# Dynamic 3x3 convolution on one core: the input projection moved to 64x64 tiles, with new orders around it

## The chip, the cores and the metric

The kernel runs on one core of a Trainium2 chip. A time is the device time of one execution in microseconds (us). Engines are called by the profile's names: PE (matmuls), PEld (PE's weight loads), DVE (VectorE), ACT (ScalarE), POOL (GpSimd) and SP (which here issues every DMA).

## The reference

For each of 32 images (256 channels, 48x48 pixels, float32), with 64 inner channels:

```python
x_n = _gn(x)                                  # group norm, 32 groups of 8 channels
f = relu(einsum('oc,nchw->nohw', Wc, x_n) + bc)          # 256 -> 64 channels
gk1 = relu(mean(x_n, (2, 3)) @ Wc.T + bc)
g_kern = (gk1[:, :, None] * Wkk + bkk).reshape(N, Cm, 3, 3)
sk = relu(einsum('oc,nckl->nokl', Wc, block_max(x_n)) + bc)   # maxima of 3x3 blocks
dynW = relu(einsum('oj,ncjkl->nockl', Wck, stack([g_kern, sk], 2)) + bck)
y = conv3x3(f[n], dynW[n]) + b_ad             # each image has weights of its own
out = x + einsum('oc,nchw->nohw', Wf, y) + bf            # 64 -> 256 channels
```

## The kernel before

**Data.** An image lies in SBUF as X: two halves `t` of 128 channels, each in two row halves `h` of 24 rows. X is a ring of 7 images, loaded 5 ahead and overwritten in place by the result.

**Projection f.** The scaled weights `wcn_t` are made by DVE (L947) at the end of `normalise(n)`. `project_f(n)` (L1142) makes f in three chunks of 8 rows (384 pixels), last chunk first. A chunk is four matmuls that contract 128 channels into 64 outputs, `h` choosing the output partitions, into banks 2, 3 and 4. Chunk 2 carries 11 more columns, the features, from which DVE's `gains(n)` makes the inputs of POOL's `weight_sums(n)` (L492 to L497). ACT reads f out twice (`f_high` L660, `f_full` L666).

**Convolution.** f and the dynamic weights are split in float16 parts: `conv_main(term, n)` (L1065) has term 0 (high by high), 1 (high f, low weights) and 2 (low f, high weights), each 36 matmuls on four 64x64 tiles (row tile `q`, column tile `h`) over 480 columns, in banks 0 and 1. `conv_rest(n)` (L1116) does the four middle rows. POOL makes the low parts: `f_low` (L507) and `weights_low` (L519). ACT copies the main result to Y (`y_main_out`, L558), DVE adds up the rest (`y_rest_out`, L926).

**Output.** `product(n, k, ...)` (L1177) makes unit k of six: half `t`, one of three pieces (480, 480 or 192 columns), on four 64x64 tiles, into two banks. DVE adds bias and X to it in place (`leave`, L815). In most images unit 3 is instead read out by ACT (L547) and added by POOL (L472); these are the `aided` units.

**Statistics.** ACT makes channel means (L581) and sums of squares (L568), DVE maxima (L891, L904). `group_sums(n)` (L1289) adds them over groups on PE; DVE makes `variance`, `negate_mean` and, after ACT's square root (`deviation`, L633), `normalise`.

**Order.** Every engine has a list written out by hand, in steps i = 1 to 30. PE's for step i from 3 on:

```python
conv_main(0, i); unit(0, i - 1); group_sums(i + 1); unit(1, i - 1)
conv_main(1, i); project_f(i + 1); conv_main(2, i); conv_rest(i)
unit(2, i - 1); unit(3, i - 1); unit(4, i - 1); unit(5, i - 1)
```

## Time and profile before

| | |
|---|---|
| median of 3 runs | 516.79 us (516.51 to 518.01) |
| the profiled execution | 518.17 us, of which the profile's span is 516.5 us |
| busy share of the span | PE 96%, ACT 87%, DVE 78%, POOL 67% |
| mean busy share of the 16 DMA engines in queue 1 | 80.1% |

A row of instructions tells its start in the span, its time, the engine, the source line and the shapes. A matmul of float32 appears as two records. Instructions of one engine overlap a little, so the distance between starts is the time that one takes from its successor.

### The profile page before, as it was taken

How to read it: one execution, taken by the hardware profiler on the slowest of the kernel's cores; microseconds unless marked ns; L12 is line 12 of the kernel's file. 1: busy time of each engine (PE TensorE's matmuls, PEld its weight loads, DVE VectorE, ACT ScalarE, POOL GpSimd, SP SyncE). 2: the span in 40 equal slices, each digit the busy share in tenths (PEclk: the TensorE clock that was granted, in tenths of full speed). 3: DMA queues.
4: the chain of work that ended last, by engine and by line, in shares of the span. 5: the costliest groups of instructions: out<-in, count | busy, mean ns of one | idle time of the engine just before them, and what ended most of it. 6: DMA issues, size and time to landing. Idle time of an engine off the chain costs nothing.

```text
span 516.5 us, 18046 instructions
## 1 busy us (share of the span) xinstructions
PE 495.9 (96%) x7690; PEld 289.5 (56%) x7690; DVE 404.5 (78%) x654; ACT 448.8 (87%) x512; POOL 345.6 (67%) x231
## 2 busy tenths in 40 slices
PE   4898999999999999999999999999999999999993
PEld 2354656555665555566655555665555566555571
DVE  6779898788787878878888887787888778787554
ACT  5679999999999999999999999999999999997321
POOL 5133775676676767667676776777677667776743
PEclk9789999999999999999999999999999999999997
DMA  8955577998888889987988998888899988555477
GB/s 339 419 206 198 211 295 296 355 369 333 321 309 311 305 341 368 345 322 293 331 320 318 362 361 297 311 329 302 318 371 347 336 312 328 203 198 198 193 285 277
DMA packets 48863, 157.92 MB, mean 306 GB/s; under 512 B 4752, under 2 KB 15888, under 8 KB 48784
## 3 DMA queue, kind: packets, MB, share of 16 engines
q1 hardware_dynamic: 48784, 156.78, 80.1%
q8 instruction: 61, 1.00, 0.8%
q14 instruction: 18, 0.15, 0.1%
HBM read 75.94 MB, written 75.50 MB: 293 GB/s over the span
## 4 chain that ended last, share of the span: by engine, by line
PE 91%; DVE 3%; DMA 2%; ACT 2%; issue 1%; POOL 1%; DVEq 0%; SPq 0%
PE ps L1065 34%; PE ps L1142 25%; PE ps L1177 23%; PE ps L1116 7%; DMA stack<-f_lo 1%; PE ps L1078 1%; PE ps L1289 1%; DVE X L815 1%; DMA const<-consts 1%; DVE strips L871 1%; POOL f_lo L507 0%; ACT unused L568 0%; ACT f L666 0%; DVE feats L891 0%; ACT dyn_hi L687 0%
## 5 line engine op out<-in xcount | busy, mean ns | idle before, releaser
L815 DVE SCALAR_TENSOR_TENSOR X<-ps,out_bias,X 128x960 f32<-128x960 f32 (+1 forms) x162 | 157.1, 975 | 21.4 <-PE ps L1177 21.3
L1177 PE MATMUL ps<-Y,const 64*64 64x480 f32 (+1 forms) x1536 | 142.6, 487 | 0.6 <-DVE X L815 0.5
L1142 PE MATMUL ps<-X,wcn_t 128*64 128x384 f32 (+1 forms) x768 | 133.3, 497 | 0.8 <-DVE wcn_t L947 0.8
L568 ACT ACTIVATE unused<-X,neg_mean 128x2304 bf16<-128x2304 f32 x60 | 132.0, 2201 | 0.4 <-DVE neg_mean L958 0.4
L581 ACT ACTIVATE unused<-X 128x2304 bf16<-128x2304 f32 x60 | 126.6, 2110 | 0.0
L891 DVE TENSOR_REDUCE feats<-X 128x6 f32<-128x1536 f32 x64 | 109.3, 1744 | 0.0
L472 POOL TENSOR_TENSOR X<-X,lone 128x960 f32<-128x960 f32 x30 | 67.1, 2238 | 49.0 <-DVE wcn_t L947 41.8
L1142 PEld LDWEIGHTS ps<-X,wcn_t 128*64 128x64 f32 x768 | 52.9, 138 | 72.2 <-issue 68.9
L507 POOL TENSOR_TENSOR f_lo<-f,f_hi 128x1152 f16<-128x1152 f32 x32 | 71.2, 2224 | 22.1 <-ACT f L666 22.1
L1177 PEld LDWEIGHTS ps<-Y,const 64*64 64x64 f32 x1536 | 61.1, 133 | 21.1 <-DVE Y L926 11.1
L1065 PE MATMUL ps<-f_hi,dyn_hi 64*64 64x480 f16 x1152 | 68.5, 372 | 3.7 <-ACT dyn_hi L687 2.7
L519 POOL TENSOR_TENSOR dyn_lo<-dyn_b,dyn_hi 128x576 f16<-128x576 f32 x32 | 41.1, 1285 | 40.3 <-ACT dyn_hi L679 40.1
L1065 PE MATMUL ps<-f_hi,dyn_lo 64*64 64x480 f16 x1152 | 67.0, 368 | 0.1
L1065 PE MATMUL ps<-f_lo,dyn_hi 64*64 64x480 f16 x1152 | 67.0, 372 | 0.0
L1065 PEld LDWEIGHTS ps<-f_hi,dyn_hi 64*64 64x64 f16 x1152 | 48.7, 107 | 26.8 <-issue 13.6
L492 POOL TENSOR_TENSOR dyn_a<-const,pool_g 128x576 f32<-128x576 f32 x30 | 34.9, 1164 | 42.9 <-DVE pool_g L839 42.9
L904 DVE TENSOR_REDUCE feats<-X 128x3 f32<-128x768 f32 x64 | 60.2, 941 | 0.0
L1065 PEld LDWEIGHTS ps<-f_hi,dyn_lo 64*64 64x64 f16 x1152 | 45.9, 107 | 24.4 <-issue 13.3
L1065 PEld LDWEIGHTS ps<-f_lo,dyn_hi 64*64 64x64 f16 x1152 | 33.8, 107 | 35.9 <-issue 17.2
L660 ACT ACTIVATE f_hi<-ps,f_bias 128x1152 f16<-128x1152 f32 x32 | 38.5, 1204 | 9.1 <-PE ps L1142 8.2
L497 POOL TENSOR_TENSOR dyn_a<-dyn_a,const 128x576 f32<-128x576 f32 x30 | 42.7, 1423 | 2.4
L1116 PE MATMUL ps<-stack,dyn_hi 64*64 64x192 f16 x1152 | 43.7, 245 | 0.3 <-DMA stack<-f_lo 0.3
(99 smaller groups left out, 558.8 us busy)
## 6 DMA issues: line engine op xcount, KB each, us to landing
X<-x SPq DMA_DIRECT2D x63, 1152.0 KB, 7.8
out<-X SPq DMA_DIRECT2D x61, 1152.0 KB, 7.3
out<-X SPq DMA_DIRECT2D x6, 480.0 KB, 3.5
stack<-f_hi SPq DMA_DIRECT2D x64, 32.5 KB, 2.3
stack<-f_lo SPq DMA_DIRECT2D x64, 32.5 KB, 4.4
X<-x SPq DMA_DIRECT2D x2, 576.0 KB, 7.1
upper<-f_hi SPq DMA_DIRECT2D x32, 32.5 KB, 2.6
out<-X SPq DMA_DIRECT2D x3, 192.0 KB, 2.1
```

The lines of the kernel that those rows point to most:

```text
L472: nc.gpsimd.tensor_tensor(out, out, unit_lone(n, k), ALU.add).then_inc(added, 1)
L497: nc.gpsimd.tensor_tensor(dyn_a[:], dyn_a[:], b0, ALU.add).then_inc(dyn_step, 1)
L507: nc.gpsimd.tensor_tensor(f_lo[inner], f32[:], f_hi[inner], ALU.subtract) \
L568: nc.scalar.activation(unused[:, t], pixels(u, t), ACT.Square, scale=1.0 / SIDE, bias=neg_mean[:, n % 2, 1:2], accum_out=feats[:, (n + 1) ...
L581: nc.scalar.activation(unused[:, t], pixels(u, t), ACT.Identity, scale=1.0 / PIX, accum_out=feats[:, n % 2, t, MEAN:MEAN + 1]).then_inc(me ...
L815: nc.vector.scalar_tensor_tensor(out=out, in0=unit_psum(piece, bank), scalar=out_bias[:, t:t + 1], in1=out, op0=ALU.add, op1=ALU.add).then ...
L891: nc.vector.tensor_reduce(feats[:, n % 2, t, 0:4 * K].rearrange("p (k l) -> p k l", k=2)[:, :, 0:K], X[:, at:at + 2 * pitch].rearrange("p ...
L904: nc.vector.tensor_reduce(feats[:, n % 2, t, K:2 * K], X[:, at:at + 2 * pitch].rearrange("p (k f) -> p k f", k=2)[:, :, 0:rows] .rearrange ...
L1065: mm = nc.tensor.matmul(ps[CM * h:CM * (h + 1), CONV_BANKS[q], 0:MAIN], w[lanes, n % 2, tap, :], f[lanes, n % 2, r:r + MAIN_ROWS, LEFT - 1 ...
L1116: mm = nc.tensor.matmul(ps[CM * h:CM * (h + 1), rest_bank(n) + q, 0:REST], w[lanes, n % 2, taps[h], :], f[lanes, n % 2, r:r + REST_ROWS, L ...
L1142: mm = nc.tensor.matmul(ps[CM * h:CM * (h + 1), F_BANK + c, 0:width], wcn_t[:, n % 2, t, :], X[:, at:at + width], start=(t == 0), stop=(t ...
L1177: mm = nc.tensor.matmul(ps[rows, bank + q, col:col + width], wft[lanes, t, rows], Y[lanes, n % 2, at:at + width], start=True, stop=True)
```

## The change

`project_f` now contracts 64 channels at a time on four 64x64 tiles. The two row tiles may not add to the same bank at once, so each goes through the six (chunk, half) pairs in its own order (`F_TURNS`), and hands a bank to the other through the semaphores `handed`, which PE raises and PE waits for. It stands behind unit 0 in PE's step, from step 4 on. Steps 1 to 3 keep the old matmuls (`project_chunks`) in an order of their own. `group_sums(i + 2)` stands at the end of each step from 3 on; from step 4 on it is the only one there. All six units up to image 29 are read out by DVE, in other banks; ACT and POOL lose unit 3, DVE loses `wcn_t` (POOL's `projection` makes it), and the orders of DVE, ACT, POOL and SP are new. The last two images keep their units.

```diff
+F_TURNS = (((2, 0), (2, 1), (1, 0), (1, 1), (0, 0), (0, 1)),
+           ((1, 0), (0, 0), (0, 1), (2, 0), (2, 1), (1, 1)))
+F_BEGINS = ((0, 0), (1, 0), (1, 1))
+F_ENDS = ((1, 4), (0, 5), (1, 5))
+F_LEAVES = ((1, 0), (0, 1), (1, 2), (0, 3))
+F_ENTERS = {(0, 2): 1, (1, 3): 1, (0, 4): 2, (1, 5): 2}
...
+OUT_UNITS = ((0, 0, 6, 0), (0, 1, 6, 0), (1, 0, SHARED, SHARED_AT), (1, 1, 2, 0),
+             (0, 2, 6, 0), (1, 2, 6, REST))
+FIRST_UNITS = OUT_UNITS[:4] + ((0, 2, 2, 0), (1, 2, 2, REST))
+ORDER = (0, 1, 4, 5, 2, 3)
+TURN = 3
...
-            if n < UNAIDED or n == N - 3:
-                return ()
-            return {N - 2: PENULT_AIDED, N - 1: LAST_AIDED}.get(n, AIDED)
+            return {N - 2: PENULT_AIDED, N - 1: LAST_AIDED}.get(n, ())
...
             for i in range(N):
-                stack_rows(f_hi, 0, i + 1)
-                if i + AHEAD < N:
-                    load(i + AHEAD, 0)
-                    load(i + AHEAD, 1)
-                if i == N - 2:
-                    store(i - 1, 0)
-                    store(i - 1, 1)
-                stack_rows(f_lo, 1, i + 1)
-                if 0 < i < N - 2:
-                    store(i - 1, 0)
-                    store(i - 1, 1)
+                if i < N - 1:
+                    if inside(i - 2):
+                        store(i - 2, 1)
+                    if i + AHEAD < N:
+                        load(i + AHEAD, 0)
+                    stack_rows(f_hi, 0, i + 1)
+                    if i + AHEAD < N:
+                        load(i + AHEAD, 1)
+                    if inside(i - 1):
+                        store(i - 1, 0)
+                    stack_rows(f_lo, 1, i + 1)
+            store(N - 3, 1)
...
+            def projection(n):
+                if TURN + 1 < n < N:
+                    pool.wait_ge(norm_step, count(n, 3, NORM_STEPS))
+                    wait(pool, f_mm, n, -CHUNKS, CHUNKS)
+                    nc.gpsimd.tensor_scalar(wcn_t[:, n % 2], wct[:], norm[:, n % 2, 2:3], norm[:, n % 2, 4:5],
+                                            ALU.mult, ALU.mult).then_inc(wcn_ready, 1)
...
             for i in range(1, N):
-                add_x(3, i - 2)
                 weight_sums(i + 1)
+                f_low(i + 1)
                 weights_low(i + 1)
-                f_low(i + 1)
+                projection(i + 2)
...
             f_out(3)
+            y_main_out(2)
...
             for i in range(EARLY, N):
-                deviation(i + 1)
+                if i <= TURN:
+                    deviation(i + 1)
                 features(i + 1)
                 square_sum(0, i + 2)
                 square_sum(1, i + 2)
                 channel_mean(0, i + 3)
                 f_out(i + 1)
-                if i == N - 1:
-                    unit(3, i - 1)
-                y_main_out(i)
-                weights_high(i + 1)
-                if i < N - 1:
-                    unit(3, i - 1)
-                channel_mean(1, i + 3)
+                if i < TURN:
+                    y_main_out(i)
+                    weights_high(i + 1)
+                    channel_mean(1, i + 3)
+                else:
+                    channel_mean(1, i + 3)
+                    weights_high(i + 1)
+                    if i == N - 1:
+                        unit(3, i - 1)
+                    y_main_out(i)
+                    deviation(i + 2)
...
             variance(2)
             outer_maxima(1, 2)
-            for i in range(1, N - 1):
+            for i in range(1, TURN + 1):
+                if i < EARLY:
+                    unit(3, i - 2)
                 if i > 1:
                     middle_maxima(1, i + 1)
+                if i > 1:
                     variance(i + 1)
                 if i >= EARLY:
                     negate_mean(i + 2)
+                    unit(3, i - 2)
                 normalise(i + 1)
-                unit(1, i - 1)
                 middle_maxima(0, i + 2)
+                unit(0, i - 1)
                 gains(i + 1)
-                unit(0, i - 1)
                 outer_maxima(0, i + 2)
                 if i < EARLY:
                     negate_mean(i + 2)
+                unit(1, i - 1)
                 outer_maxima(1, i + 2)
-                y_rest_out(i)
-                if i in DVE_MAIN:
-                    y_main_out(i)
-                unit(2, i - 1)
-                unit(3, i - 1)
                 unit(4, i - 1)
                 unit(5, i - 1)
+                unit(2, i - 1)
+                if i == TURN:
+                    middle_maxima(1, i + 2)
+                    variance(i + 2)
+                    negate_mean(i + 3)
+                y_rest_out(i)
+                if i == TURN:
+                    normalise(i + 2)
+            for i in range(TURN + 1, N - 1):
+                unit(3, i - 2)
+                middle_maxima(0, i + 2)
+                unit(0, i - 1)
+                outer_maxima(0, i + 2)
+                gains(i + 1)
+                middle_maxima(1, i + 2)
+                unit(1, i - 1)
+                outer_maxima(1, i + 2)
+                unit(4, i - 1)
+                unit(5, i - 1)
+                unit(2, i - 1)
+                variance(i + 2)
+                negate_mean(i + 3)
+                y_rest_out(i)
+                normalise(i + 2)
+            unit(3, N - 3)
...
-                    wait_left(pe, n - 1, 0 if n < N - 1 else 2)
+                    wait_left(pe, n - 1, 2 if n == N - 1 else 1 if n <= TURN else 5)
...
             def project_f(n):
-                if inside(n):
-                    begin_f(n)
-                    for c in reversed(range(CHUNKS)):
-                        project_chunk(n, c)
+                u = n % RING
+                begin_f(n)
+                pe.wait_ge(feats_read, count(n, 1))
+                for k in range(len(F_TURNS[0])):
+                    for q, h in ((0, 0), (1, 1), (0, 1), (1, 0)):
+                        c, t = F_TURNS[q][k]
+                        if (q, k) in F_ENTERS:
+                            pe.wait_ge(handed[1 - q][h], count(n - TURN - 2, F_ENTERS[q, k], 2))
+                        lanes = slice(CM * q, CM * (q + 1))
+                        width = CPIX + FEATS if c == CHUNKS - 1 else CPIX
+                        at = half(u, t) + HPAD * h + CPIX * c
+                        mm = nc.tensor.matmul(ps[CM * h:CM * (h + 1), F_BANK + c, 0:width],
+                                              wcn_t[lanes, n % 2, t, :], X[lanes, at:at + width],
+                                              start=(q, k) in F_BEGINS, stop=(q, k) in F_ENDS)
+                        if (q, k) in F_LEAVES:
+                            mm.then_inc(handed[q][h], 1)
+                        if (q, k) in F_ENDS and h != q:
+                            mm.then_inc(f_mm, 1)
...
                 if k == 0:
                     pe.wait_ge(y_main, count(n, 1))
+                    pe.wait_ge(y_rest, count(n, 1))
                     if n == 0:
                         pe.wait_ge(out_weights, 1)
-                        pe.wait_ge(y_rest, 1)
+                if k == 1:
+                    wait_left(pe, n, 0)
+                if k == 4:
+                    if n < TURN:
+                        pe.wait_ge(f_evac, count(n + 2, 2, 2))
                     else:
-                        wait_left(pe, n - 1, 4)
-                if k == 1:
-                    pe.wait_ge(f_evac, count(n + 1, 2, 2))
-                    if n > 0:
-                        wait_left(pe, n - 1, 5)
+                        wait_left(pe, n, 1)
                 if k == 2:
-                    pe.wait_ge(f_evac, f_left)
+                    pe.wait_ge(f_evac, count(n + 2, 2, 2))
+                    pe.wait_ge(var_ready, count(n + 2, 1))
+                    pe.wait_ge(neg_ready, count(min(n + 3, N - 1), 1))
+                    pe.wait_ge(gains_ready, count(n + 2 - SUMS, 1))
                 if k == 3:
...
-                    pe.wait_ge(f_evac, f_left)
-                    pe.wait_ge(var_ready, count(min(n + 2, N - 1), 1))
-                    pe.wait_ge(neg_ready, count(min(n + 3, N - 1), 1))
-                    pe.wait_ge(gains_ready, count(min(n + 2, N - 1) - SUMS, 1))
-                if k == 4:
-                    pe.wait_ge(y_rest, count(n + 1, 1))
-                if k == 5:
-                    wait_left(pe, n, 2)
-                product(n, k, *OUT_UNITS[k])
+                    pe.wait_ge(f_evac, count(n + 2, 2, 2))
+                    if n < TURN:
+                        wait_left(pe, n, 5)
+                product(n, k, *units(n)[k])
...
             for i in range(1, N - 1):
                 conv_main(0, i)
-                unit(0, i - 1)
-                if i >= EARLY:
-                    group_sums(i + 1)
-                unit(1, i - 1)
-                if i < EARLY:
-                    group_squares(i + 1)
-                conv_main(1, i)
-                project_f(i + 1)
-                if i < EARLY:
-                    group_means(i + 2)
-                conv_main(2, i)
+                if i <= TURN:
+                    if i < EARLY:
+                        group_squares(i + 1)
+                    else:
+                        group_sums(i + 1)
+                    conv_main(1, i)
+                    unit(0, i - 1)
+                    project_chunks(i + 1)
+                    if i < EARLY:
+                        group_means(i + 2)
+                    unit(1, i - 1)
+                    conv_main(2, i)
+                    unit(4, i - 1)
+                    unit(5, i - 1)
+                    unit(2, i - 1)
+                else:
+                    unit(0, i - 1)
+                    project_f(i + 1)
+                    unit(1, i - 1)
+                    conv_main(1, i)
+                    unit(4, i - 1)
+                    unit(5, i - 1)
+                    unit(2, i - 1)
+                    conv_main(2, i)
                 conv_rest(i)
-                unit(2, i - 1)
+                if i > TURN:
+                    group_sums(i + 2)
                 unit(3, i - 1)
-                unit(4, i - 1)
-                unit(5, i - 1)
+                if i == TURN:
+                    group_sums(i + 2)
```

## Rows read from the trace of the kernel before

**Rows 1.** The page's first part: busy time, share of the span, instructions

```profile
PE   4898999999999999999999999999999999999993
...
DVE  6779898788787878878888887787888778787554
```

**Rows 2.** Timeline of PE, one step and the next one's start: start us, us, instruction

```profile
253.39 2.10 PE L1065 MATMUL ps<-f_hi,dyn_hi 64*64 64x480 f16 x36
255.26 1.04 PE L1177 MATMUL ps<-Y,const 64*64 64x480 f32 x8
256.07 0.29 PE L1289 MATMUL ps<-feats,const 64*64 64x4 f32 x4
256.18 1.04 PE L1177 MATMUL ps<-Y,const 64*64 64x480 f32 x8
257.01 2.08 PE L1065 MATMUL ps<-f_hi,dyn_lo 64*64 64x480 f16 x36
259.02 4.13 PE L1142 MATMUL ps<-X,wcn_t 128*64 128x395 f32 x24
263.08 2.07 PE L1065 MATMUL ps<-f_lo,dyn_hi 64*64 64x480 f16 x36
...
264.98 0.25 PE L1116 MATMUL ps<-stack,dyn_hi 64*64 64x192 f16 x1
...
268.37 2.10 PE L1065 MATMUL ps<-f_hi,dyn_hi 64*64 64x480 f16 x36
```

**Rows 3.** Timeline, PE's first weight loads of an f

```profile
244.04 0.20 PEld L1142 LDWEIGHTS ps<-X,wcn_t 128*64 128x64 f32 x4 [0.39 <-issue]
```

**Rows 4.** Timeline of DVE in the same step

```profile
256.43 0.22 DVE L932 TENSOR_SCALAR norm<-ps 128x1 f32<-128x1 f32 x1 [0.66 <-PE ps L1289]
...
256.92 0.16 DVE L940 RECIPROCAL norm<-norm 128x1 f32<-128x1 f32 x1
...
260.62 0.22 DVE L832 TENSOR_SCALAR f_bias<-ps,const 128x1 f32<-128x1 f32 x1 [0.67 <-PE ps L1142]
...
261.15 1.21 DVE L815 SCALAR_TENSOR_TENSOR X<-ps,out_bias,X 128x960 f32<-128x960 f32 x1
262.28 3.40 DVE L891 TENSOR_REDUCE feats<-X 128x6 f32<-128x1536 f32 x2
...
266.38 0.56 DVE L926 TENSOR_REDUCE Y<-ps 128x192 f32<-128x384 f32 x1 [0.70 <-PE ps L1116]
```

**Rows 5.** Timeline of POOL in the same step, the first and the last operation of the weight sums

```profile
261.31 1.16 POOL L492 TENSOR_TENSOR dyn_a<-const,pool_g 128x576 f32<-128x576 f32 x1 [1.04 <-DVE pool_g L839]
...
265.16 1.43 POOL L497 TENSOR_TENSOR dyn_a<-dyn_a,const 128x576 f32<-128x576 f32 x1
```

**Rows 6.** Timeline of ACT in the same step

```profile
259.21 2.20 ACT L568 ACTIVATE unused<-X,neg_mean 128x2304 bf16<-128x2304 f32 x1
...
261.41 2.11 ACT L581 ACTIVATE unused<-X 128x2304 bf16<-128x2304 f32 x1
...
263.52 1.20 ACT L660 ACTIVATE f_hi<-ps,f_bias 128x1152 f16<-128x1152 f32 x1
...
265.72 0.95 ACT L558 ACTIVATE Y<-ps 128x960 f32<-128x960 f32 x1
266.62 0.68 ACT L679 ACTIVATE dyn_hi<-dyn_a 128x576 f16<-128x576 f32 x1
...
267.79 1.04 ACT L547 ACTIVATE lone<-ps,out_bias 128x960 f32<-128x960 f32 x1
```

**Rows 7.** Timelines: ACT's square root in step 3, PE's starts of steps 4 and 31

```profile
76.89 0.20 ACT L633 ACTIVATE norm<-norm 128x1 f32<-128x1 f32 x1 [1.03 <-DVE norm L932]
...
88.57 2.10 PE L1065 MATMUL ps<-f_hi,dyn_hi 64*64 64x480 f16 x36
...
493.11 2.10 PE L1065 MATMUL ps<-f_hi,dyn_hi 64*64 64x480 f16 x36
```

**Rows 8.** Waits from 480 us to the end: waiter, releaser, us, times, longest

```profile
PE ps L1116 <- DMA stack<-f_lo: 0.3, 1, 0.3
```

More of the change, by code:

```diff
@@ L231, in build @@
         f_mm = sem("f_mm")
+        handed = [[sem(f"handed_{q}_{h}") for h in range(2)] for q in range(2)]
         f_evac = sem("f_evac")
@@ L297, in units, with order, made @@
         def units(n):
+            if n < TURN:
+                return FIRST_UNITS
             return {N - 2: PENULT_UNITS, N - 1: LAST_UNITS}.get(n, OUT_UNITS)
         def aided(n):
-            if n < UNAIDED or n == N - 3:
-                return ()
-            return {N - 2: PENULT_AIDED, N - 1: LAST_AIDED}.get(n, AIDED)
+            return {N - 2: PENULT_AIDED, N - 1: LAST_AIDED}.get(n, ())
+        def order(n):
+            return range(UNITS) if n >= N - 2 else ORDER
+        def made(n, k):
+            if n < N - 2 and k == 4:
+                k = 5
+            return count(n, order(n).index(k) + 1, UNITS)
         def direct(n):
-            order = ORDER if n < N - 2 else range(UNITS)
-            return tuple(k for k in order if k not in aided(n))
+            return tuple(k for k in order(n) if k not in aided(n))
         def results(n, k):
@@ L808, in weight_bounds, with leave @@
                 nc.vector.reciprocal(bnd[:, 13:14], bnd[:, 12:13]).then_inc(bounds_ready, 1)
-            def leave(n, k, t, piece, bank):
-                dve.wait_ge(out_mm, count(n, k + 1, UNITS))
+            def leave(n, k, t, piece, bank, col):
+                dve.wait_ge(out_mm, made(n, k))
                 if n == 0:
@@ L1170, in project_features, with product @@
                 mm.then_inc(feats_mm, 1)
-            def product(n, k, t, piece, bank):
+            def product(n, k, t, piece, bank, col):
                 at, width, _ = PIECES[piece]
-                col = unit_at(bank)
                 for q, h in ((0, 0), (1, 1), (0, 1), (1, 0)):
```

54 lines of the change are left out of this document (24 added, 30 removed).

## The prediction

> **What bounds the kernel now.** I read the page first: PE is busy for 96% of the span, DVE for 78% [rows 1]. Then PE's timeline of one steady step, with the starts of its parts subtracted [rows 2]. The step lasts 268.37 - 253.39 = 14.98 us, and no row in it has an idle time; (493.11 - 88.57) / 27 = 14.98 says the same of steps 4 to 30 [rows 7]. So a step costs what PE's instructions cost, and the reader should ask which part takes longer than its columns. The parts, by starts [rows 2]:
>
> - conv_main(0) 1.87, unit 0 0.81, group sums 0.11, unit 1 0.83
> - conv_main(1) **2.01**, f **4.06**, conv_main(2) 1.90
> - conv_rest and the four last units 3.39
>
> conv_main(0) and conv_main(1) are the same 36 matmuls over 480 columns. The one ahead of a unit takes 1.87, the one ahead of f 0.14 more. A unit pays 0.81 for four tiles of 480 columns, or 1.69 ns a column. The old f, two column tiles at a time over 2 x (384 + 384 + 395) columns for each, is 2326 columns deep: 3.93 at that price, 0.13 less than its 4.06. The load row, of the step before, shows where this goes: the first weights of f are loaded at 244.04, 14.98 before the 259.02 of its first matmul in the next step and so together with its own, after 0.39 us without a load [rows 3]. They are not loaded behind the convolution.
>
> The Trainium skill says so too (TensorEngine Tiling (Array Packing), Key Properties): a change of tiling mode drains the array. The trace agrees, with 0.14 + 0.13 us for one f. The page promises no gain from 64x64 tiles beyond that, as 64 rows at a time need twice the matmuls, four instead of two abreast.
>
> **The change, part by part** (times in us after a step's start):
>
> *f on 64x64 tiles.* Six turns, of which each tile has two with 395 columns: 2326 columns at 1.69 ns are 3.93. Everything in the step now has one shape, so conv_main(1), with a unit on either side, takes 1.87. Change in a step: -0.14 - 0.13 = **-0.27**; new step 14.71. Bounds: if conv_main(2) fell to 1.87 as well and f to 3.90, -0.33; if f kept 4.06, -0.14.
>
> *The eight hand-overs in f.* A tile enters a bank that the other row tile left two turns earlier, so one whole turn (384 columns, 0.65) lies between. The end of a product reaches another engine in 0.27: chunk 2 of the old f is 790 columns, 1.33, and DVE starts on it at 260.62, 1.60 after f's start [rows 2, 4]. So the waits are over before they are met: 0. Price from above: the old f has three increments and 0.13 beyond its columns, at most 0.04 for each, or 0.35 for eight. I take 0, as the idle time in front of the loads [rows 3] already explains the 0.13.
>
> The Trainium skill speaks against me here (TensorE: Matmul & The Clock Gate, The cost: per-tile semaphore tail): every increment adds about 26 ns, one after the other. By that page eight would cost 0.21 a step, an estimate, and the step would gain 0.06. No run here shows it yet.
>
> *The new order on PE.* conv_main(0) 1.87; unit 0 2.68; f 6.61; unit 1 7.43; conv_main(1) 9.30; units 4 and 5 (192 columns, 0.32 each) 9.95; unit 2 10.76; conv_main(2) 12.66; conv_rest 13.78 (the 3.39 less 1344 columns); group sums 13.89; unit 3 14.71. Now each wait that this order meets:
>
> - *f and its banks.* f needs banks 2 and 3, which unit 3 of two images back leaves. DVE sees the group sums 0.36 after their start [rows 2, 4], at 14.14; the root comes back 0.49 later, 14.63; y_rest (0.56) fills that until 14.95; the three small steps and unit 3 behind them begin by 15.6, and unit 3 takes 1.21 [rows 4]: 16.8, which is 2.1 in the next step. f starts at 2.68: spare 0.6. Before, this unit had been read out long ahead of f.
> - *wcn on POOL.* It needs the same small steps (15.6) and POOL's f_low and weights_low (12.2 + 3.5 = 15.7). The trace shows no such operation there; it is 128 elements a lane where L492 has 576 in 1.16 [rows 5]. Between 0.2 (in proportion) and 1.2, it ends by 16.9, 2.2 in the next step: hidden by at least 0.4.
> - *unit 4 after DVE's unit 1.* Unit 1 is read from 7.43 + 0.27 to 8.9; PE comes at 9.30: spare 0.4.
> - *conv_main(0) after Y.* The longest chain. Chunk 2 of f is ready after five turns (1942 columns, 3.28) and 0.27: 6.23. From there to POOL 0.69; the weight sums 265.16 + 1.43 - 261.31 = 5.28, end 12.20 [rows 4, 5]. ACT's high part and ReLU 1.17, Y 0.95 [rows 6]: 14.37. PE wants Y at 14.71: spare 0.3. It is now in front of nothing else, since unit 3's read (1.04) has left ACT.
> - *DVE's load.* One more unit (1.13 by starts), less wcn: from 78% to at most 86%. The two outer maxima (3.40) are apart now, so a unit waits less for them [rows 4].
> - *SP.* A load waits for a store and holds what stands behind it: the last of f_hi's, f_lo's rows. These are wanted by conv_rest, more than 10 us later. Loads run five images ahead. Cost 0.
>
> Steps 4 to 30: 27 x (-0.27) = **-7.3**. The last of them has no group sums: **-0.1**.
>
> *Steps 1 to 3* keep the old f. Their group sums come straight after conv_main(0), without two units ahead of them, so PE waits for ACT's squares; unit 1 falls behind f, 0.8 in step 1. The sum is best read at ACT in step 3: Y of image 2, once on DVE, now stands ahead of the squares (0.95 [rows 6], some 0.3 of it in idle time), so the root of 76.89 [rows 7] comes at 77.55. Behind it: features 0.3, two squares 4.4, a mean 2.1, f twice 2.2, another mean 2.1, high and ReLU 1.2, Y 0.95 [rows 6]: 13.3, so Y of image 3 is there at 90.9, where step 4 used to start at 88.57 [rows 7]: **+2.3**. Bounds: +0.8 (step 1's alone) and +5, if waits in all three add up.
>
> *The end.* f_lo of image 31 is made before its low weights and its rows go out before the last stores; conv_rest(31) waited 0.3 for them [rows 8]: **-0.3**; 0 if a store holds the queue instead.
>
> Sum: -7.3 - 0.1 + 2.3 - 0.3 = **-5.4 us**. The profiled execution took 518.17, with 1.7 outside its span of 516.5, and would take 512.8. It was 1.4 above the median, so the median goes from 516.79 to **511.4**.
>
> **Rivals.**
>
> *A, my forecast:* 508.8 (f 3.90, conv_main(2) 1.87: 27 x -0.06 = -1.6; the start 1 better) to 513.5.
>
> *B, the hand-overs cost.* Speaking for it: 8 new increments and 8 waits of PE for itself, none in the trace. Against: one whole turn of room, and the old 0.13 explained otherwise. At half of the bound, 0.17 a step, it costs 27 x 0.17 = 4.6: 516.0, no change to be measured; at the whole bound 9.5: 520.9. The price of the Trainium skill's page (above) would give 27 x 0.21 = 5.7 and so 517.1, an estimate from its figure.
>
> *C, the chain f, gains, POOL, ACT, Y becomes the bound (the other sign).* Place: conv_main(0) waits for Y. Spare 0.34. For it: POOL already hands its sums over at 266.59 and ACT starts at 266.62 [rows 5, 6], so that chain is tight today. Against: every row in it is measured, and f starts 3 us earlier in the step. If it is x late, steps 4 to 30 cost 27 x (x - 0.34) more; from x = 0.54 on the kernel is slower than before (27 x 0.20 = 5.4). At x = 0.8 it is 12.4: 523.8. DVE's units, 0.4 and 0.6 spare, would look the same.
>
> *D, the change doesn't do what it says:* the 0.27 belongs to float32 behind float16, not to the tile shape. Against: the units are float32 too and conv_main(0) is at 1.87. It would leave +1.9: 518.7.
>
> *E, the start costs 5:* 514.1, else as A.
>
> **How the numbers follow.** A 0.58, B 0.14, C 0.12, D 0.05, E 0.11. Predicted 511.4, as A's. A measurement of this kernel tells 0.3% (1.6 us) from no change. Faster: A, E and half of B, 0.76; same: the other half of B and some of D, 0.10; slower: C and the rest of D, 0.14. Range: below 508.5 one in ten; above, it takes in A, E and B up to 516.5, leaving C and D: 508.5 to 516.5.
>
> **What would show it.** In the profile after: a step of 14.7 by the starts of conv_main(0); conv_main(1) at 1.87 and f at 3.93 from its first matmul to unit 1's; PEld's loads of f ahead of its matmuls; step 4's start near 91. Rival B shows as an f of over 4.0 with all else right; C as idle time of PE ahead of conv_main(0), released by ACT's Y; a late DVE unit as idle time ahead of f or unit 4. My forecast is wrong if a step is above 14.85, or if step 4 starts after 94.

## The result, and the profile after

| | before | after |
|---|---|---|
| median | 516.46 us (515.76 to 518.11, 20 runs) | **514.65 us** (512.62 to 522.86, 20 runs) |
| ratio to before, 95% interval | | 0.9963 (0.9949 to 0.9977) |
| profiled execution, its span | 518.17, 516.5 | 516.37, 514.5 |

The change gains 1.8 us by the medians, and the same 1.8 us between the two profiled executions. I had forecast 5.4. The time lies in the range and the sign is right, but two thirds of the gain are missing, and there is something in the table that I hadn't thought of at all: before spreads over 2.4 us, after over 10.2. The longest run of after, 522.86, had a lower mean granted clock (0.979) and is left out of the ratio; the next one took 518.70, which still makes a spread of 6.1.

The page of the kernel after, rows of its first parts and of its last, answering to [rows 1]:

```profile
span 514.5 us, 19208 instructions
## 1 busy us (share of the span) xinstructions
PE 491.2 (95%) x8338; PEld 383.5 (75%) x8338; DVE 419.3 (82%) x653; ACT 428.2 (83%) x486; POOL 296.1 (58%) x231
...
q1 hardware_dynamic: 48784, 156.78, 86.1%
q8 instruction: 66, 1.08, 0.8%
...
out<-X SPq DMA_DIRECT2D x61, 1152.0 KB, 10.8
...
stack<-f_lo SPq DMA_DIRECT2D x64, 32.5 KB, 8.2
```

PE has 648 more records of matmuls, 24 in each of 27 steps, since f at 64x64 has 48 where it had 24, and as many more of weight loads. For these the queue that brings code (q8) has fetched 66 pieces of 16 KB, 61 before. The transfers carry the same bytes, but take longer: a store lands after 10.8 us (7.3 before), f_lo's rows after 8.2 (4.4 before).

**A clean step is what was forecast.** PE's timeline of one, answering to [rows 2]:

```profile
179.87 2.15 PE L1120 MATMUL ps<-f_hi,dyn_hi 64*64 64x480 f16 x36
181.74 1.08 PE L1252 MATMUL ps<-Y,const 64*64 64x480 f32 x8
182.55 4.18 PE L1220 MATMUL ps<-X,wcn_t 64*64 64x395 f32 x48
186.46 1.08 PE L1252 MATMUL ps<-Y,const 64*64 64x480 f32 x8
187.26 2.15 PE L1120 MATMUL ps<-f_hi,dyn_lo 64*64 64x480 f16 x36
189.13 1.73 PE L1252 MATMUL ps<-Y,const 64*64 64x192 f32 x24
190.59 2.15 PE L1120 MATMUL ps<-f_lo,dyn_hi 64*64 64x480 f16 x36
...
194.49 2.24 PE L1120 MATMUL ps<-f_hi,dyn_hi 64*64 64x480 f16 x36
```

By starts: f 186.46 - 182.55 = 3.91 (forecast 3.93, 4.06 before), conv_main(1) 189.13 - 187.26 = 1.87 (1.87; 2.01 before), the whole step 14.62 (14.71; 14.98 before). The rows of the other engines in this step are where the forecast put them too. PEld, DVE, POOL and ACT, answering to [rows 3 to 6]:

```profile
182.15 0.24 PEld L1220 LDWEIGHTS ps<-X,wcn_t 64*64 64x64 f32 x4 [0.16 <-issue]
```
```profile
180.72 1.21 DVE L850 SCALAR_TENSOR_TENSOR X<-ps,out_bias,X 128x960 f32<-128x960 f32 x1
...
186.16 0.22 DVE L867 TENSOR_SCALAR f_bias<-ps,const 128x1 f32<-128x1 f32 x1 [0.38 <-PE ps L1220]
```
```profile
180.91 0.45 POOL L536 TENSOR_SCALAR wcn_t<-const,norm 128x128 f32<-128x128 f32 x1
...
190.72 1.43 POOL L518 TENSOR_TENSOR dyn_a<-dyn_a,const 128x576 f32<-128x576 f32 x1
```
```profile
193.34 0.95 ACT L587 ACTIVATE Y<-ps 128x960 f32<-128x960 f32 x1
```

The first weights of f are now loaded 0.40 ahead of its first matmul, where they used to fall together with it. Unit 3 is read from 0.85 into the step (forecast 0.9), the gains follow at 6.29 (6.23), the weight sums end at 12.28 (12.20), Y is there at 14.42 (14.37), and POOL's wcn, which I could only bound between 0.2 and 1.2, takes 0.45.

**The start is longer.** PE's timeline of step 1, and a table by stretches of it (length, busy time of PE, PEld, DVE, ACT and POOL, the granted clock as a share of full speed, the DMA share, GB/s):

```profile
42.86 0.28 PE L1345 MATMUL ps<-feats,const 64*64 64x2 f32 x4 [1.54 <-ACT unused L597]
43.27 3.13 PE L1120 MATMUL ps<-f_hi,dyn_lo 64*64 64x480 f16 x36
46.18 1.62 PE L1252 MATMUL ps<-Y,const 64*64 64x480 f32 x8
47.73 4.13 PE L1194 MATMUL ps<-X,wcn_t 128*64 128x395 f32 x24
...
57.99 2.14 PE L1120 MATMUL ps<-f_hi,dyn_hi 64*64 64x480 f16 x36
```
```profile
40.50:43.00 2.50, 0.96 (x20) 0.37 (x12) 2.00 (x2) 2.31 (x3) 2.50 (x2) 1.00 0.76 168
43.00:47.70 4.70, 4.57 (x48) 1.81 (x46) 3.59 (x7) 4.25 (x5) 0.22 (x1) 0.64 1.02 388
47.70:57.90 10.20, 10.20 (x162) 6.66 (x162) 8.57 (x11) 7.86 (x9) 7.72 (x6) 1.00 0.27 70
```

PE waits 1.54 us for ACT's squares. The clock granted after that wait is 0.64 in the mean of the second stretch, so for a good part of it the lower level, 1.2 GHz; conv_main(1) takes 46.18 - 43.27 = 2.91 instead of 1.87, and a unit 1.55 instead of 0.81. That is 1.8 us, of which I had none. The clock doesn't always fall behind this wait: of the five traces that have it (after and kernels 1 to 4 below) it fell in four, and kernel 2 is the exception. Step 4's start answers to [rows 7], as does ACT's root:

```profile
77.47 0.20 ACT L662 ACTIVATE norm<-norm 128x1 f32<-128x1 f32 x1 [0.64 <-DVE norm L961]
```
```profile
90.87 2.07 PE L1120 MATMUL ps<-f_hi,dyn_hi 64*64 64x480 f16 x36 [0.42 <-ACT Y L587]
```

Both are on the forecast to 0.1 us (77.55 and 90.9), and PE waits for Y, as it said. But this is agreement by luck, since step 1 starts at 38.67 here and at 40.59 in the trace of before. From step 1 to step 4 it is 52.20 against 47.98: **+4.2**, not +2.3.

**Some steps are not clean.** Step 4 to step 31 last 491.73 - 90.87 = 400.86, or 14.85 each. Clean steps have 14.62 to 14.72, 14.67 in the mean, and 27 of them would be 396.1; 4.8 are lost. Before had no such steps: each has 14.98. Part of the loss shows in the chain of waits between 330 and 410 us:

```profile
327.03 11.23 DMA out<-X
...
343.48 0.60 SPq L413
...
344.12 10.83 DMA stack<-f_lo
...
355.09 1.38 PE ps L1171 x49
...
379.49 1.67 PE ps L1120 x31
381.16 0.82 issue
381.98 0.56 PE ps L1120 x5
...
387.76 0.47 issue
388.23 0.49 PE ps L1252
```

Two different things. At 355.09 PE had waited for the rows of f_lo, which took 10.83 us, behind a store that took 11.23. At 381.16 PE stopped in the middle of conv_main(1), after 31 of 36 matmuls, with nothing that releases it: the view calls that issue. The step with the first took 15.54. The second stands, with a third at 388.23, in a step of 16.61; these two steps are 2.8 us over clean ones together. The step behind them took 15.22, and two others 15.34 and 15.03. The remaining 0.4 us lies in steps that are a little longer than clean.

| profiled executions, us | before | after | difference | forecast |
|---|---|---|---|---|
| start of step 1 | 40.59 | 38.67 | -1.9 | 0 |
| steps 1 to 3 | 47.98 | 52.20 | +4.2 | +2.3 |
| steps 4 to 30 | 404.54 | 400.86 | -3.7 | -7.4 |
| from step 31 to the span's end | 23.36 | 22.74 | -0.6 | -0.3 |
| outside the span | 1.67 | 1.87 | +0.2 | 0 |
| sum | 518.17 | 516.37 | -1.8 | -5.4 |

The first line is chance: other executions of either kernel reach step 1 between 38.7 and 40.7. With step 1 at the same time, this one would have been no faster than before; but it also lost more in steps 4 to 30 than most of the traces below.

### The profile page after: what moved, and what is told of

It reads as the page before. It is cut to its first block, busy times and chain, and to the rows that moved or that the text cites. A ratio compares the mean times of both kernels' runs of the same rounds, so it can differ in the third digit from the quotient of the medians.

```text
span 514.5 us, 19208 instructions
## 1 busy us (share of the span) xinstructions
PE 491.2 (95%) x8338; PEld 383.5 (75%) x8338; DVE 419.3 (82%) x653; ACT 428.2 (83%) x486; POOL 296.1 (58%) x231
## 3 DMA queue, kind: packets, MB, share of 16 engines
q8 instruction: 66, 1.08, 0.8%
## 4 chain that ended last, share of the span: by engine, by line
PE 72%; DMA 7%; ACT 2%; SPq 1%; DVE 1%; issue 0%; DVEq 0%; ACTq 0%
PE ps L1120 27%; PE ps L1252 20%; PE ps L1220 18%; PE ps L1171 6%; DMA out<-X 5%; DMA stack<-f_lo 2%; ACT unused L610 1%; DVE X L850 1%; ACT unused L597 0%; SPq L413 0%; SPq L376 0%; SPq L418 0%; ACT f_hi L689 0%; DVEq L153 0%; ACT f L695 0%
## 5 line engine op out<-in xcount | busy, mean ns | idle before, releaser
L850 DVE SCALAR_TENSOR_TENSOR X<-ps,out_bias,X 128x960 f32<-128x960 f32 (+1 forms) x189 | 185.3, 1009 | 20.1 <-PE ps L1252 19.5
L1252 PE MATMUL ps<-Y,const 64*64 64x480 f32 (+1 forms) x1536 | 170.8, 488 | 0.5 <-issue 0.5
L513 POOL TENSOR_TENSOR dyn_a<-const,pool_g 128x576 f32<-128x576 f32 x30 | 34.9, 1164 | 169.7 <-DVE pool_g L874 169.7
L1220 PE MATMUL ps<-X,wcn_t 64*64 64x384 f32 (+1 forms) x1296 | 116.6, 486 | 0.0
L1220 PEld LDWEIGHTS ps<-X,wcn_t 64*64 64x64 f32 x1296 | 86.8, 133 | 23.8 <-issue 3.0
L1252 PEld LDWEIGHTS ps<-Y,const 64*64 64x64 f32 x1536 | 81.5, 134 | 9.0 <-issue 3.5
L1120 PE MATMUL ps<-f_hi,dyn_lo 64*64 64x480 f16 x1152 | 73.2, 373 | 1.0 <-issue 0.8
L1120 PEld LDWEIGHTS ps<-f_hi,dyn_lo 64*64 64x64 f16 x1152 | 56.9, 107 | 15.5 <-issue 4.0
L1120 PEld LDWEIGHTS ps<-f_lo,dyn_hi 64*64 64x64 f16 x1152 | 57.1, 107 | 14.3 <-issue 3.5
L1171 PEld LDWEIGHTS ps<-stack,dyn_hi 64*64 64x64 f16 x1152 | 46.4, 106 | 2.8 <-issue 2.2
L516 POOL TENSOR_TENSOR dyn_a<-dyn_a,dyn_b 128x576 f32<-128x576 f32 x30 | 42.6, 1420 | 2.4
## 6 DMA issues: line engine op xcount, KB each, us to landing
out<-X SPq DMA_DIRECT2D x61, 1152.0 KB, 10.8
```

What stands on the lines that cost most here:

```text
L516: nc.gpsimd.tensor_tensor(dyn_a[:], dyn_a[:], dyn_b[:], ALU.add).then_inc(dyn_step, 1)
L850: nc.vector.scalar_tensor_tensor(out=out, in0=unit_psum(piece, bank, col), scalar=out_bias[:, t:t + 1], in1=out, op0=ALU.add, op1=ALU.add) ...
L1120: mm = nc.tensor.matmul(ps[CM * h:CM * (h + 1), CONV_BANKS[q], 0:MAIN], w[lanes, n % 2, tap, :], f[lanes, n % 2, r:r + MAIN_ROWS, LEFT - 1 ...
L1171: mm = nc.tensor.matmul(ps[CM * h:CM * (h + 1), rest_bank(n) + q, 0:REST], w[lanes, n % 2, taps[h], :], f[lanes, n % 2, r:r + REST_ROWS, L ...
L1220: mm = nc.tensor.matmul(ps[CM * h:CM * (h + 1), F_BANK + c, 0:width], wcn_t[lanes, n % 2, t, :], X[lanes, at:at + width], start=(q, k) in ...
L1252: mm = nc.tensor.matmul(ps[rows, bank + q, col:col + width], wft[lanes, t, rows], Y[lanes, n % 2, at:at + width], start=True, stop=True)
```

## The experiments

Three theories of what is missing: **the transfers** (SP's new order makes rows late, and PE waits); **the code** (the doubled instructions of f make PE run out of instructions now and then); **the start** (the wait and the lower clock of step 1). Runs 4 and 5 are on the older question, whether f's shape is worth 0.27 a step. From here on a kernel goes by the number of its experiment.

**1. SP's order.** (e1_sp_order) f_hi's rows go ahead of the loads, the store between them:

```diff
                     if inside(i - 2):
                         store(i - 2, 1)
-                    if i + AHEAD < N:
-                        load(i + AHEAD, 0)
                     stack_rows(f_hi, 0, i + 1)
                     if i + AHEAD < N:
-                        load(i + AHEAD, 1)
+                        load(i + AHEAD, 0)
                     if inside(i - 1):
                         store(i - 1, 0)
+                    if i + AHEAD < N:
+                        load(i + AHEAD, 1)
                     stack_rows(f_lo, 1, i + 1)
```

> The changed kernel with one difference in SP's list: rows of f_hi first, then the first load, then the store of half 0, then the second load, so that each load comes as late as it can behind the store that it waits for. Transfers theory (SP waits for a store to land before a load, falls behind, and f_lo's rows come late): the excess of about 4.8 us in steps 4 to 30 over 27 steps of 14.67 goes mostly away, 510.5 to 512.5 us. Code theory (PE is short of instructions, since f now has twice as many): nothing changes, 514.6. VectorE theory (its fuller list is what is late now and then): 514.6 as well.

Measured: 515.82 us (12 runs), 0.9981 (0.9967 to 0.9996). Its profiled execution was the best of the twelve (514.22), without a wait for f_lo's rows, at 14.74 a step. The median is no better than after's. Late rows are a loss of some executions, not the main one.

**2. Loads four images ahead instead of five,** (e2_ahead4) so that a load doesn't wait for a store issued one step before.

```diff
-AHEAD = 5
+AHEAD = 4
```

> The changed kernel with loads 4 images ahead instead of 5, in the same ring of 7: a load then waits for a store that was issued a whole step earlier. Transfers theory: SP never waits for a landing, 511 to 513 us. Code and VectorE theories: 514.6 us.

Measured: 514.71 us (12 runs), 0.9965 (0.9950 to 0.9981): nothing again, but its highest is 517.09. In its trace no row waits for a transfer, and 27 steps take 399.01. What is left there is one stop at f:

```profile
302.66 3.10 PE L1220 MATMUL ps<-X,wcn_t 64*64 64x384 f32 x33 [1.14 <-issue]
```

The clock of step 1 wasn't lowered in this execution, and the step took 17.71, which is just what I had forecast for it (16.92 before + 0.8). PE's wait of 1.54 us is there as in after. From step 1 to step 4 it is 50.59: without the lowered clock the start costs 2.6 against before, not 4.2.

**3. Half of each store.** (e3_half_stores) 12 of the 24 rows of each row half are left unwritten, in all images up to 29.

```diff
-                sp.dma_start(od[n, :, t, :].rearrange("p (s f) -> p s f", s=2), pixels(n % RING, t)) \
+                sp.dma_start(od[n, :, t, :].rearrange("p (s f) -> p s f", s=2)[:, :, 0:HPIX // 2],
+                             pixels(n % RING, t)[:, :, 0:HPIX // 2]) \
```

> The changed kernel, storing only the first 12 of the 24 rows of each row half for all whole-half stores (images 0 to 29 and one half of image 30); the rest of the output is left out. It tells the compute order alone. Transfers theory: every steady step 14.6 to 14.7, no wait for rows of f_lo, 510 to 511.5 us. Code theory, if code loading is slow for a reason of its own: 514.6; if it is slow because the transfers fill the same engines, it goes away with them. VectorE theory: 514.6.

Measured: 514.40 us (6 runs), 0.9954 (0.9938 to 0.9970). The share of queue 1 between 200 and 400 us falls from 93.7% to 77.6%, the time hardly moves, and a stop of 0.30 at 302.54 is still there. The transfers are not the bound.

**4. The old f in the kernel after.** (e4_old_f) All else is new: orders, group sums, banks.

```diff
-            def project_f(n):
-                ...
+            project_f = project_chunks
```

> The changed kernel with the old matmuls of f (two tiles of 128x64) in the new order. Shape theory: f back to 4.06 and conv_main(1) or whichever stands ahead of f to its 0.14 more, a step of 14.93 to 14.98; with 27 steps +7.5 us less what the longer step gives the transfers back (up to 4.8): 517.5 to 522 us. Rival (the new order brought the gain, not the tile shape): near 514.6.

Measured: 522.32 us (6 runs), 1.0110 (1.0085 to 1.0134). Steps 4 to 30 take 405.01, 15.00 each; 61 pieces of code, no stop. This is the cleanest answer on the shape: f on 64x64 tiles is worth 15.00 - 14.67 = 0.33 a step, and all the rest of the change is worth nothing in a step (15.00 against 14.98) and costs 4.2 at the start (52.16 from step 1 to step 4). Its median is 5.6 us above that of before.

**5. The new f alone, in the kernel before.** (e5_f_alone) Its f must wait for unit 1 of two images back, which DVE reads.

```diff
             def project_f(n):
-                if inside(n):
-                    begin_f(n)
-                    for c in reversed(range(CHUNKS)):
-                        project_chunk(n, c)
+                u = n % RING
+                begin_f(n)
+                pe.wait_ge(feats_read, count(n, 1))
+                if inside(n - 2):
+                    wait_left(pe, n - 2, 1)
+                for k in range(len(F_TURNS[0])):
+                    ...
```

> The kernel before with f on four 64x64 tiles and nothing else (f also waits for unit 1 of two images back at its start). Shape theory: conv_main(1) and f lose 0.3 of the step, but chunk 2 of f is ready after five turns instead of two, 1.95 later, and POOL's sums and ACT's high weights, for which the next conv_main(0) waits, come that much later; they end 1.2 ahead of it now (high weights start at 266.62 and take 0.6, conv_main(0) starts at 268.37), so it waits 0.7 to 0.8 a step: a step of 15.4, in all about 10 us slower than before, 527. Rival (f alone brings the gain and the new orders nothing): 508 to 510.

Measured: 579.79 us (6 runs), 1.1212 (1.1181 to 1.1242), 17.09 a step. Slower was expected, by a sixth of that and by another wait, for Y behind the gains. Its chain of waits, one round of it:

```profile
256.30 3.53 PE ps L1174 x35
...
259.85 0.22 DVE f_bias L842
...
260.38 1.21 DVE X L825
261.59 3.32 DVE feats L901 x2
264.91 0.47 DVE Y L936
...
265.43 1.56 PE ps L1207 x16
...
273.38 3.53 PE ps L1174 x36
```

f, then DVE's list in its old order (a unit, two outer maxima, the rest of Y), then PE's units, then f again: a ring that goes through DVE, with 273.38 - 256.30 = 17.08 for one round. So the new orders are not worth time of their own, but are what makes the new f possible.

**6. The start.** (e6_start) Unit 0 goes ahead of the group squares in steps 1 to 3, so that PE works while ACT makes them.

```diff
                 if i <= TURN:
+                    unit(0, i - 1)
                     if i < EARLY:
                         group_squares(i + 1)
...
                     conv_main(1, i)
-                    unit(0, i - 1)
                     project_chunks(i + 1)
```

> The changed kernel with unit 0 ahead of the group sums in steps 1 to 3 (as before), so that PE has work while ACT makes the squares. Start theory (steps 1 to 3 cost 4.2 us instead of 2.3, of which 1.6 to 1.9 because PE waits and TensorE's clock is then granted at 1.2 GHz for conv_main(1) and unit 0 of step 1): no lower clock in step 1, step 1 at 17.7 instead of 19.3, and 0.8 off step 2: 512 to 513 us. Rival (the squares and y_main on ACT bound the start, not PE): step 4 starts where it did, 91 to 92, and the median stays at 514.6.

Measured: 514.46 us (8 runs, 511.41 to 516.43), 0.9936 (0.9911 to 0.9961). Step 1 takes 17.71 (19.32 in after), with the clock at full speed; step 2 gains 0.15 where 0.8 was expected. Steps 1 to 3 are 50.29, 1.9 less than in after. But kernel 2, which has after's order, took 17.71 for step 1 too. So 1.6 of the 1.9 is the clock, and the new place of unit 0 is worth 0.3 by itself. The profiled execution was the longest of the eight, and shows what a stop can set off. PE's timeline there, and the table by stretches:

```profile
196.62 3.00 PE L1120 MATMUL ps<-f_hi,dyn_hi 64*64 64x480 f16 x27 [2.06 <-issue]
```
```profile
193.80:196.60 2.80, 0.76 (x13) 0.28 (x5) 2.71 (x6) 2.80 (x4) 1.38 (x2) 1.00 0.96 273
196.60:200.10 3.50, 3.48 (x32) 1.90 (x36) 0.00 (x0) 3.50 (x3) 0.00 (x0) 0.51 1.03 415
200.10:205.00 4.90, 4.90 (x63) 3.89 (x59) 3.79 (x6) 0.49 (x3) 0.25 (x1) 1.00 0.80 271
```

PE has no instruction for 2.06 us, and then works for 3.5 us at a granted clock of 0.51, 1.2 GHz. This one step took 18.62, 3.9 us more than a clean one: the stop, and 1.8 us for the clock.

**7. More code in the kernel before,** (e7_before_more_code) two waits ahead of each matmul of f and of the units, on a semaphore that has long passed them; 1152 instructions more in all.

```diff
+                        pe.wait_ge(pads_zero, 3)
+                        pe.wait_ge(pads_zero, 2)
                         mm = nc.tensor.matmul(ps[CM * h:CM * (h + 1), F_BANK + c, 0:width],
```

> The kernel before with two waits, satisfied since the start, ahead of each matmul of f and of the units: 72 more for PE in a step. Code theory (PE's instructions come in 16 KB pieces on a DMA queue; the new f needs 5 more of them, and one that comes late stops PE in the middle of f): some 66 to 70 pieces instead of 61, and stops of PE with no releaser of 0.3 to 1.3 us behind pieces 10 us apart, 518 to 521 us. Rival (the stops come from the order of transfers in SP's new list): no stops, a step of 14.98, 516.5 us.

Measured: 536.28 us (5 runs), 1.0362 (1.0343 to 1.0382). 66 pieces, no stop over 0.3 us, 15.61 a step in the mean. The edit isn't what I took it for: the 36 instructions that it adds to a step, one for each matmul, are waits that are already met, and still cost (15.61 - 14.98) / 36 = 17 ns each. Twelve of them stand in f and cost nothing there (4.06 from f to conv_main(2), as before), so the 24 of the units pay. Steps that are longer in this way leave more time for the code, so the run is a weak test of the code theory. Time grew with the instructions: over the whole span the program goes through 35.9 in a us, hardly more than before (18046 / 516.5 = 34.9) and less than after (19208 / 514.5 = 37.3).

**8. Both: unit 0 first, and four images ahead.** (e8_start_ahead4)

> e6 with loads 4 images ahead. If start and transfers are two separate losses, 0.5 to 2 us below e6: 511 to 512.5. If the transfers cost nothing in most runs, as the run with 4 ahead alone (514.7) says, the same as e6.

Measured: 513.87 us (6 runs, 512.59 to 515.82), **0.9934** (0.9911 to 0.9958). It has the lowest ratio of the kernels that compute everything; its interval and after's still overlap. In its trace steps 1 to 3 take 50.30 and steps 4 to 30 398.70, with one stop:

```profile
300.48 3.10 PE L1220 MATMUL ps<-X,wcn_t 64*64 64x384 f32 x33 [0.95 <-issue]
```

**9. The kernel before once more.** (before_again)

> The kernel before, unchanged, for a second trace of it. If its first trace started late by chance, step 1 starts near 39.5 instead of 40.59 and step 4 near 87.5 instead of 88.57; steps of 14.98 and an end of 23.4 as before. Code theory: 61 pieces, no stop of PE without a releaser above 0.3 us in steps 4 to 30. Rival (such stops come in any kernel as often): one or two of them.

Measured: 517.06 us (one run). Each of its steps takes 14.98, 27 of them 404.48, and from step 1 to step 4 it is 47.97; step 1 starts at 39.97. 61 pieces, no stop, though its pieces come as much as 11.4 us apart.

**10. Less code,** (e9_less_code) in kernel 8: the products of conv_rest with the low part of the weights are left out, 36 instructions a step.

```diff
                 tiles = (
-                    high + [(dyn_lo, middle, (TAPS - 1 - tap, tap)) for tap in first[:-1]],
-                    [(dyn_lo, above, taps) for taps in zip(first, last)] + high,
+                    high,
+                    high,
                 )
```

> e8 with the low-weight products of conv_rest left out, 18 matmuls and 18 loads of a step, so that a step has as many PE instructions as before the change. The work left out is 5 of 14 turns of 192 columns, 0.4 us a step, 12.5 us in all. Code theory: 61 or 62 pieces, no stops, so another 1 to 2 us below that: 499.5 to 501 us, with little spread. Rival: e8's time less 12.5, 501.4 us, and stops as in e8.

Measured: 505.15 us (4 runs, 504.65 to 506.04), 0.9776 (0.9763 to 0.9789). 62 pieces, no stop, each step 14.48. Steps 4 to 30 take 390.99, 7.7 less than in kernel 8. The work left out accounts for 0.19 of a clean step (14.67 - 14.48; I had put it at 0.4), 5.1 in 27; the other 2.6 is what kernel 8 loses in steps that aren't clean (398.70 - 396.1).

**11. More code,** (e10_more_code) in kernel 8: two met waits ahead of each matmul of f and of each unit matmul of 480 columns, 1160 instructions.

> e8 with two satisfied waits ahead of each matmul of f and of the 480-column units, which adds some 40 instructions to a step. Code theory: 71 to 74 pieces, and several stops of PE without a releaser, each ending 1.2 to 1.5 us after a piece has landed; 518 to 530 us, of which the waits themselves cost less than 0.3 a step (8). Rival: no more stops than in e8, and only the waits' own cost, at most 522 us, the same in every step.

Measured: 532.22 us (6 runs, 526.72 to 538.01); the ratio, which leaves out the two longest runs, is 1.0257 (1.0220 to 1.0294). 71 pieces. A clean step is 14.87, 0.20 more than in after; that is 5.4 us, of the 17 that it is slower than kernel 8 by the ratios. The profiled execution, the longest of the six, has five stops, 8.7 us together. Two of them, and the table by stretches around the first of these:

```profile
295.78 1.11 PE L1257 MATMUL ps<-Y,const 64*64 64x480 f32 x2 [2.19 <-issue]
...
360.71 6.01 PE L1222 MATMUL ps<-X,wcn_t 64*64 64x395 f32 x48 [2.14 <-issue]
```
```profile
294.00:296.00 2.00, 0.22 (x2) 0.23 (x3) 0.00 (x0) 2.00 (x3) 0.00 (x0) 0.99 1.03 405
296.00:299.50 3.50, 3.50 (x22) 2.81 (x25) 1.77 (x2) 1.37 (x2) 0.00 (x0) 0.52 1.02 421
299.50:305.00 5.50, 5.50 (x85) 4.87 (x81) 4.19 (x7) 2.39 (x3) 2.34 (x3) 1.00 0.32 127
```

**12. Y of image 2 by VectorE,** (e11_start_dve) in kernel 8, as in the kernel before.

```diff
                 outer_maxima(1, i + 2)
+                if i == 2:
+                    y_main_out(i)
                 unit(4, i - 1)
```

> e8 with Y of image 2 read out by VectorE, as before the change, instead of ScalarE ahead of image 4's squares. Start theory: the root of step 3, and with it the ScalarE list that sets step 4's start, comes 0.65 to 0.9 earlier: step 4 starts 0.6 to 0.9 nearer to step 1 (50.3 in e8), 512.5 to 513.3 us. Rival (VectorE, with a unit more in that step, is now late itself): no change, 513.9.

Measured: 513.24 us (10 runs), 0.9945 (0.9923 to 0.9966). Steps 1 to 3 take 50.60 (50.30 in kernel 8): what ACT gives up there DVE has to do, and it is as late. The rest of the start's cost isn't got back by moving one piece of work. I put it down to the order of the group sums; no run shows that.

**Where the stops lie.** In the records of the code queue each piece has a start and an end. The transfers' view of after brackets the one ahead of the stop of 381.16; the columns are packets, MB and the share of 16 engines in the half microsecond from 379.5 on:

```profile
q8 instruction: 1, 0.02, 12.0%
```

This piece ends at 380.58; PE stopped at 381.16 and goes on at 381.98, 1.40 behind it. All stops of PE of 0.3 us or more without a releaser from step 4 on, in all traces but that of kernel 5 (where PE idles in each step), against the piece before:

| kernel | PE goes on | stop | the piece ended | PE goes on after it by |
|---|---|---|---|---|
| after | 381.98 | 0.82 | 380.58 | 1.40 |
| after | 388.23 | 0.47 | 386.79 | 1.44 |
| 2 | 302.66 | 1.14 | 301.30 | 1.36 |
| 3 | 302.54 | 0.30 | 301.29 | 1.25 |
| 6 | 196.62 | 2.06 | 195.25 | 1.37 |
| 8 | 300.48 | 0.95 | 299.11 | 1.37 |
| 11 | 232.22 | 1.99 | 230.71 | 1.51 |
| 11 | 295.78 | 2.19 | 294.50 | 1.28 |
| 11 | 360.71 | 2.14 | 359.09 | 1.62 |
| 11 | 410.63 | 0.76 | 409.21 | 1.42 |
| 11 | 425.93 | 1.66 | 424.71 | 1.22 |

Eleven of eleven end 1.2 to 1.6 us after a piece has landed, in any part of the step (a unit, f, either convolution), while pieces come some 8 us apart. They stand in kernels of 66 and 71 pieces; those with 61 or 62 have none (before twice, 4, 10). Kernels 1, 7 and 12 have 66 and none in their one trace, so 66 makes stops possible and not certain.

PE's own instructions can be counted in the traces, which says more than the pieces do. Take PE's matmuls, weight loads and waits together in the order of their starts: after has 16999 for its 66 pieces and kernel 11 18159 for 71, so a piece holds about 256. The first instruction behind each of the eleven stops has a number that is 193 to 196 above a multiple of 256. The wait for f_lo's rows at 355.09, which has a releaser, is 26 above one. So PE stops where a piece ends and goes on after the next has landed.

The same count tells how many instructions PE still has, up to the next such place, when a piece lands. The fewest from step 4 on, in every trace but that of kernel 5:

| no stop | | stops | |
|---|---|---|---|
| before, twice | 84, 76 | after | 5, 4 |
| 7 | 54 | 3 | 7 |
| 10 | 39 | 2, 6, 8 | 0 |
| 4 | 37 | 11 (five times) | 0 or 1 |
| 1, 12 | 23, 17 | | |

At 33 of PE's instructions in a us, the 1.2 us from a landing to PE's going on are 40 instructions; this is an estimate of how many have to be left for a landing to cost nothing. It fits the longer steps that have no stop. In after the one of 15.34 falls behind from number 191 above a multiple of 256 on (110.5 us), after a landing with 17 left, and the one of 15.03 from the same number (152.4 us), with 43 left. In kernels 1 and 12 the steps of 15.34 and 15.29 start to do so near the same number, at 301.6 and 299.6.

Nor are the late pieces spread by chance alone. In kernels 2, 3, 8 and 11 it is the same one, ahead of PE's instruction 9665 (9666 in 11), at 295.8 to 302.7 us, and it is the one of the two long steps of 1 and 12 just named.

## Why the prediction was right and wrong

- **The tile shape, -0.27 a step: right.** A clean step gains 0.31 against before, by 4 against after 0.33; my bound was 0.33. That is 14.67 where I had forecast 14.71. Kernel 4 takes rival D away: it is the shape, not float32 behind float16.
- **The eight hand-overs at 0: right.** f takes 3.91 from start to start with all its increments, below the 3.93 of its columns. Rival B is refuted, and with it, here, the rule of the Trainium skill (TensorE: Matmul & The Clock Gate, The cost: per-tile semaphore tail) as I had applied it: its 0.21 isn't there.
- **The new order and its waits: right.** DVE, POOL and ACT stand within 0.1 us of the forecast where I gave their places, and no clean step waits. Rival C is refuted.
- **Steps 4 to 30, "27 x (-0.27) = -7.3": the step that failed.** The clean step is even better than forecast, 27 x (14.67 - 14.98) = -8.4. The product is wrong, as it takes each step as clean. "A step costs what PE's instructions cost" was read from a trace in which it holds for every step, and I carried it over to a kernel with 521 records of matmuls and weight loads for an image instead of 481 (2 x 8338 and 2 x 7690, over 32). I counted the new matmuls as columns and not as code. In after's trace 4.8 us are lost: 0.9 to late rows, 2.5 in the step of the two code stops and the one behind it, 1.0 in two steps that fall behind where a piece of code ends, and 0.4 in small pieces. Kernel 4 (61 pieces) and kernel 10 (62) run clean, kernel 11 (71) has five stops.
- **"SP. Cost 0": wrong at times.** "These are wanted by conv_rest, more than 10 us later" was worked out from before's landing times. f_lo's rows took 10.83 in the row shown, and cost one step 0.87. By 1 and 2 it is not what sets the median.
- **The start, +2.3: mis-sized, +4.2.** What the sum left out is the lowered clock after PE's wait of 1.54: it is 1.6 of the 4.2 (52.20 against 50.59 in kernel 2) and was on none of my lists. Without it the start costs 2.6, close to the forecast, with 0.8 in step 1 (17.71) as forecast. The waits of all three steps don't add up to my bound of +5: step 2 takes 16.04, no more than the 16.13 before.
- **The end, -0.3:** -0.6 measured. The -0.1 of step 30 is there (14.61).

So the sum, with what the runs show for the terms: -8.4 for clean steps, +4.2 for the start, -0.6 for the end, +0.2 outside; that is -4.6, and the median's -1.8 leaves 2.8 for what a typical execution loses in steps that aren't clean. After's trace lost 4.8, that of kernel 6 5.0, those of kernels 1, 2, 3, 8 and 12 between 1.8 and 2.9. This fits the spread as well: the number of stops differs from trace to trace, and one stop with the clock behind it cost 3.9. But only one execution of each kernel has a trace, so for the others this is argued.

What is shown is that the stops follow the landing of code, come with more code, and all stand at the end of a piece; that is PE running out of instructions. **What stays open** is why some pieces land late. It isn't the distance between pieces: 11.4 us apart does no harm in before, where 8.7 stops kernel 11. It isn't simply the load on the transfers either: with half of the stores (3) most pieces land earlier (in the median with 189 instructions left, 136 in after), but the tightest one still stopped PE. Nor can I say how often an execution without a profile has such stops.

## What to carry to other kernels

An engine that is busy for all of a step has two resources to count, its columns and its instructions. Ask of a change that splits matmuls what it adds to the code fetched per microsecond, and look at the spread of the times as well as at the median: here it went from 2.4 to 10.2 us (6.1 without the longest run). Compare kernels by stages from a start that both have, since absolute positions in a trace move by chance, by 2 us here. And a wait of TensorE in the middle of full work is to be priced with the clock that may follow: 1.54 us of waiting took 1.6 us more in step 1, in four traces of five.

## What the runs showed of the hardware

- **Code can be a bound on TensorE.** At 37 instructions of the program in a us it is nearly hidden, and at times not: stops of 0.3 to 2.2 us, each at one place in PE's count of 256 instructions and ending 1.2 to 1.6 us after a piece of 16 KB has landed. The Trainium skill (Runtime: NRT & Kernel Launch, Instruction fetch mechanics) has the blocks of 16 KiB, and 1.08 MB in 66 pieces agree. It says that crossing one is mostly hidden, since dispatch is slower than the fill. For most pieces the traces agree; in eleven places they don't.
- **After a stop the granted clock can be 0.5,** 1.2 GHz: after 2.06 us without an instruction (6), 2.19 and 2.14 (11), and after the wait of 1.54 in step 1 in four traces of five. After stops of 1.99 and 1.66 (11) and after that wait in kernel 2 it stayed at full speed.
- **One f of 128x64 tiles among 64x64 ones cost 0.33 us in each step,** 15.00 against 14.67, with the same columns. The Trainium skill (TensorEngine Tiling (Array Packing), Key Properties) says that a change of tiling mode drains the array and gives no price. That the 0.33 is this drain and nothing else of the shape is argued, not shown.
- **A wait that is already met isn't always free:** 36 in a step of before cost 0.63 us (7), none of it at f; 40 in a step of after cost 0.20, 5 ns each (11).
